# Feed-forward stage of a fused two-layer block: transposes from X itself, reordered products, and the last group's norm in two halves

## The diff under test

The staging copy `fs4` is gone: TensorE transposes from X and waits for the tiles' norms itself. The transposition of a group (`up_T`) is apart from its products (`up`) and is issued before the step that precedes them. The last attention step on TensorE is cut into three pieces; its head sums stand before down 0, its output product behind it. The two sides of ScalarE and GpSimd follow that order. The last group's second product is written half to one PSUM bank and half to another, with a signal for each half, and its sum, norm and store are done in two halves. The loops of the stage are unrolled.

```diff
-            def stage_group(g, par):
-                if not (num(g) and g < 2):
-                    pool.wait_ge(f_tr, g - 1)
+            def residual(g):
+
+                pool.wait_ge(x_ready, LN_XA1 + GT * (g + 1))
+                if g >= 2:
                     pool.wait_ge(lny_s, LN_FFN + g - 1)
-                pool.tensor_copy(fs4[:, par, :, :], tile(X, GT * g, GT)).then_inc(f_xs, 1)
-                pool.tensor_tensor(fr4[:, par, :, :], tile(X, GT * g, GT), mid(bpr, GT), ALU.add).then_inc(f_xs, 1)
-
-            pool.wait_ge(x_ready, LN_XA1 + GT)
+                pool.tensor_tensor(fr4[:, g % 2, :, :], tile(X, GT * g, GT), mid(bpr, GT), ALU.add).then_inc(f_xs, 1)
+
             pool.wait_ge(ld_ffn, 16 * 8)
-            stage_group(0, 0)
+            residual(0)
+            residual(1)
             at(xa1, NT - 1)
-            pool.wait_ge(x_ready, LN_XA1 + 2 * GT)
-            stage_group(1, 1)
             at(xa1, NT)
-            pool.wait_ge(x_ready, LN_FFN)
-            for g in range(G):
+            for g in range(G - 1):
                 if g + 2 < G:
-                    stage_group(g + 2, g % 2)
+                    residual(g + 2)
                 ln_rstd(LN_FFN + g, g % 2, GT)
+            ln_rstd(LN_FFN + 3, 1, 2)
+            ln_rstd(LN_FFN + 4, 0, 2)
...
+            copy_fx(0)
+            gelu(0)
+            copy_fx(1)
             at(xa1, NT - 1)
-            step(0, 1)
+            gelu(1)
+            copy_fx(2)
             at(xa1, NT)
-            with act.Fori(1, G // 2) as j:
-                step(j, 0)
-                step(j, 1)
+            gelu(2)
+            copy_fx(3)
+            gelu(3)
...
+            last = [bank[:, b, :].rearrange("p (j n) -> p j n", j=GT) for b in (7, 0)]
+            dve.wait_ge(f_o, G)
+            dve.wait_ge(f_xs, G)
+            dve.wait_ge(x_ready, LN_FFN + 2)
+            ln_stats(LN_FFN + 3, 1, last[0][:, 0:2, :], fr4[:, 1, 0:2, :], 2)
+            ln_norm(LN_FFN + 2, 0, 2 * GT, GT)
+            dve.wait_ge(f_o, G + 1)
+            dve.wait_ge(x_ready, LN_FFN + 3)
+            ln_stats(LN_FFN + 4, 0, last[1][:, 2:4, :], fr4[:, 1, 2:4, :], 2)
+            ln_norm(LN_FFN + 3, 1, 3 * GT, 2)
+            ln_norm(LN_FFN + 4, 0, 3 * GT + 2, 2)
...
+            def up_T(g):
+                pe.wait_ge(x_ready, LN_XA1 + GT * (g + 1))
+                if g == 0:
+                    pe.wait_ge(a_qk, 2 * NT)
+                    pe.wait_ge(a_v, 2 * NT)
+                else:
                     pe.wait_ge(f_xT, g)
                 for j in range(GT):
-                    ins = pe.transpose(bank[:, 0, P * j:P * j + P], fs4[:, par, j, :], I)
+                    ins = pe.transpose(bank[:, 0, P * j:P * j + P], X[:, GT * g + j, :], I)
                 ins.then_inc(f_tr, 1)
+
+            def up(g):
                 pe.wait_ge(f_xT, g + 1)
...
                 for j in range(GT):
                     for c in range(FC):
-                        ins = MM(bank[:, 6 + par, P * j:P * j + P], hT[:, par, c, P * j:P * j + P], w2T[:, c, :], start=(c == 0), stop=(c == FC - 1))
-                ins.then_inc(f_o, 1)
...
+                        ins = MM(bank[:, 0 if g == G - 1 and j >= 2 else 6 + g % 2, P * j:P * j + P], hT[:, g % 2, c, P * j:P * j + P], w2T[:, c, :], start=(c == 0), stop=(c == FC - 1))
+                    if j == GT - 1 or (g == G - 1 and j == 1):
+                        ins.then_inc(f_o, 1)
...
+            up_T(0)
+            up(0)
+            up_T(1)
             at(xa1, NT - 1)
-            up(1, 1)
-            at(xa1, NT)
-            pe.wait_ge(a_ptc, 8 * NT)
-            for g in range(G):
-                down(g, g % 2)
-                if g + 2 < G:
-                    up(g + 2, g % 2)
+            up(1)
+            up_T(2)
+            last_heads()
+            last_heads_T()
+            down(0)
+            last_output()
+            up(2)
+            up_T(3)
+            down(1)
+            up(3)
+            down(2)
+            down(3)
```

More of the change, by code:

```diff
@@ L36 @@
 ROUND = 12582912.0
-LN_MAMBA, LN_XA0, LN_MOE, LN_RET, LN_XA1, LN_FFN, LN_END = 0, 4, 20, 36, 52, 68, 72
-OUT_DMAS = G
+LN_MAMBA, LN_XA0, LN_MOE, LN_RET, LN_XA1, LN_FFN, LN_END = 0, 4, 20, 36, 52, 68, 73
+OUT_DMAS = G + 1
 def build(nc, a, out):
@@ L212, in build @@
         amx = carve(8)
-        fs4 = carve(2 * GW).rearrange("p (b j n) -> p b j n", b=2, j=GT)
         fr4 = carve(2 * GW).rearrange("p (b j n) -> p b j n", b=2, j=GT)
@@ L390, in _ @@
             ot = out.rearrange("t p d -> p t d")
-            for g in range(G):
-                sp.wait_ge(x_ready, LN_FFN + g + 1)
-                sp.dma_start(ot[:, GT * g:GT * g + GT, :], X[:, GT * g:GT * g + GT, :]).then_inc(stored, 16)
+            for e, (t0, k) in enumerate(((0, GT), (GT, GT), (2 * GT, GT), (3 * GT, 2), (3 * GT + 2, 2))):
+                sp.wait_ge(x_ready, LN_FFN + e + 1)
+                sp.dma_start(ot[:, t0:t0 + k, :], X[:, t0:t0 + k, :]).then_inc(stored, 16)
             sp.wait_ge(stored, 16 * OUT_DMAS)
@@ L971, in _, with copy_fx, gelu @@
             steps(act, xa1, first=2, last=NT - 2)
-            def step(j, par):
-                g = 2 * j + par
+            def copy_fx(g):
                 act.wait_ge(f_tr, g + 1)
-                if not (num(g) and g < 2):
+                if g >= 2:
                     act.wait_ge(f_h, 4 * (g - 1))
-                act.copy(fxT[:, par, :], bank[:, 0, :]).then_inc(f_xT, 1)
+                act.copy(fxT[:, g % 2, :], bank[:, 0, :]).then_inc(f_xT, 1)
+            def gelu(g):
                 for c in range(FC):
                     act.wait_ge(f_h, 4 * g + c + 1)
-                    if c == 0 and not (num(g) and g < 2):
+                    if c == 0 and g >= 2:
                         act.wait_ge(f_o, g - 1)
-                    A(hT[:, par, c, :], bank[:, 2 + c, :], ACT.Gelu, bias=bfcr[:, c:c + 1]).then_inc(f_g, 1)
-            step(0, 0)
+                    A(hT[:, g % 2, c, :], bank[:, 2 + c, :], ACT.Gelu, bias=bfcr[:, c:c + 1]).then_inc(f_g, 1)
+            copy_fx(0)
+            gelu(0)
+            copy_fx(1)
             at(xa1, NT - 1)
-            step(0, 1)
+            gelu(1)
+            copy_fx(2)
             at(xa1, NT)
-            with act.Fori(1, G // 2) as j:
-                step(j, 0)
-                step(j, 1)
+            gelu(2)
+            copy_fx(3)
+            gelu(3)
         @block.vector
@@ L1407, in _ @@
             ln_norm(LN_XA1 + NT - 1, 1, NT - 1, 1)
[L1409 to L1412, removed]
+            for g in range(G - 1):
+                if g > 0:
+                    ln_norm(LN_FFN + g - 1, 1 - g % 2, GT * (g - 1), GT)
                 dve.wait_ge(f_o, g + 1)
[L1414 to L1417, removed]
+                dve.wait_ge(f_xs, g + 1)
+                ln_stats(LN_FFN + g, g % 2, bank[:, 6 + g % 2, :].rearrange("p (j n) -> p j n", j=GT), fr4[:, g % 2, :, :], GT)
+            last = [bank[:, b, :].rearrange("p (j n) -> p j n", j=GT) for b in (7, 0)]
[9 more added lines that the diff above has]
+            ln_norm(LN_FFN + 4, 0, 3 * GT + 2, 2)
         @block.tensor
@@ L1914, in _, with down @@
             steps(pe, xa1, first=2, last=NT - 2)
-            def up(g, par):
-                pe.wait_ge(f_xs, 2 * g + 1)
-                if not (num(g) and g == 0):
+            def up_T(g):
[4 more added lines that the diff above has]
+                else:
                     pe.wait_ge(f_xT, g)
                 for j in range(GT):
-                    ins = pe.transpose(bank[:, 0, P * j:P * j + P], fs4[:, par, j, :], I)
+                    ins = pe.transpose(bank[:, 0, P * j:P * j + P], X[:, GT * g + j, :], I)
                 ins.then_inc(f_tr, 1)
+            def up(g):
                 pe.wait_ge(f_xT, g + 1)
+                if g == 0:
+                    pe.wait_ge(a_sub, 4 * NT)
                 for c in range(FC):
-                    if not (num(g) and g == 0):
+                    if g > 0:
                         pe.wait_ge(f_g, 4 * (g - 1) + c + 1)
-                    MM(bank[:, 2 + c, :], w1T[:, P * c:P * c + P], fxT[:, par, :], start=True, stop=True).then_inc(f_h, 1)
-            def down(g, par):
+                    MM(bank[:, 2 + c, :], w1T[:, P * c:P * c + P], fxT[:, g % 2, :], start=True, stop=True).then_inc(f_h, 1)
+            def down(g):
                 pe.wait_ge(f_g, 4 * g + 4)
-                if not (num(g) and g < 2):
+                if g == 0:
+                    pe.wait_ge(a_po, 2 * NT)
+                    pe.wait_ge(a_ptc, 8 * NT)
+                if g >= 2:
                     pe.wait_ge(lny_s, LN_FFN + g - 1)
@@ L1935, in down, with last_heads, last_heads_T, last_output @@
                     for c in range(FC):
-                        ins = MM(bank[:, 6 + par, P * j:P * j + P], hT[:, par, c, P * j:P * j + P], w2T[:, c, :], start=(c == 0), stop=(c == FC - 1))
-                ins.then_inc(f_o, 1)
[L1938 to L1941, removed]
-            at(xa1, NT - 1)
```

(28 more changed lines are left out.)

## The program it belongs to

```python
def _L1_ffn_ref(hidden_states, W_fc, b_fc, A_fc, B_fc, W_proj, b_proj, A_proj, B_proj):
    # qat_lora_linear: x @ fake_quant_int8(W).T + b + 2 * (x @ A.T) @ B.T
    h = qat_lora_linear(hidden_states, W_fc, b_fc, A_fc, B_fc)        # 128 -> 512
    h = jax.nn.gelu(h, approximate=False)
    h = qat_lora_linear(h, W_proj, b_proj, A_proj, B_proj)            # 512 -> 128
    return h
...
x = _layernorm(x + _L1_xattn_ref(x, ctx_1024, ctx_1024, ...), axis=-1)
x = _layernorm(x + _L1_ffn_ref(x, ...), axis=-1)
return x
```

## The kernel as it stood

| what | value |
|---|---|
| time, median of 3 runs | 1026.3 us (1021.9 to 1030.15) |
| profiled execution, its own time | 1028.89 us |
| its span | 1027.1 us |
| mean granted clock of TensorE | 0.902 of full speed |
| TensorE busy (matmul) | 855.1 us, 83% |
| VectorE, ScalarE, GpSimd busy | 76%, 51%, 54% |
| span, last two of 40 slices, TensorE busy | 7 tenths and 5 tenths |
| chain that ended last | TensorE 33%, VectorE 26%, issue 17%, GpSimd 16%, ScalarE 6% |

### Its profile

How to read it: one execution, slowest core, us unless ns; L and a number is a source line. 1 busy time by engine, 2 the same in 40 slices (tenths; PEclk the granted TensorE clock), 3 DMA queues, 4 the chain that set the end, 5 groups by cost and what they waited for, 6 DMA issues and landing times.

```text
span 1027.1 us, 16113 instructions
## 1 busy us (share of the span) xinstructions
PE 855.1 (83%) x5450; PEld 513.9 (50%) x5458; DVE 778.5 (76%) x1174; ACT 528.5 (51%) x1050; POOL 550.0 (54%) x456
## 2 busy tenths in 40 slices
PE   6949798988799985788888779998768858999775
PEld 3314343333566662223222238998546646777554
DVE  3756889988899974789989966996558974788623
ACT  3756666753577762667766743211213224677641
POOL 0345978973223222689988987774235532233222
PEclk9968999999999997779879969998869958899899
DMA  4200000000000000000000032101000000000001
GB/s 129 65 1 0 1 0 1 0 1 5 15 18 14 17 2 0 1 0 0 1 0 0 2 101 65 50 1 32 2 0 0 1 6 5 8 10 8 1 8 34
DMA packets 23330, 15.55 MB, mean 15 GB/s; under 512 B 9209, under 2 KB 19678, under 8 KB 23150
## 3 DMA queue, kind: packets, MB, share of 16 engines
q1 hardware_dynamic: 22846, 14.35, 5.3%
q10 hardware_dynamic: 432, 0.53, 0.1%
HBM read 13.81 MB, written 1.05 MB: 14 GB/s over the span
## 4 chain that ended last, share of the span: by engine, by line
PE 33%; DVE 26%; issue 17%; POOL 16%; ACT 6%; DMA 1%; DVEq 0%; ACTq 0%; POOLq 0%; another core or an unknown queue 0%; SPq 0%
POOL slots L498 4%; PE bank L1542 4%; POOL spare L511 3%; DVE X L1019 3%; POOL arena L503 3%; PE bank L1615 3%; DVE arena L1089 3%; PE bank L1684 3%; DVE arena L1158 2%; DVE spare L1089 2%; DVE slotsT L1089 2%; DVE arena L1160 2%; POOL spare L515 2%; PE bank L1928 2%; PE bank L1813 2%
## 5 line engine op out<-in xcount | busy, mean ns | idle before, releaser
L478 POOL TENSOR_TENSOR arena<-arena,hm 128x480 f32<-128x480 f32 x32 | 31.6, 986 | 132.1 <-ACT arena L820 132.1
L403 POOL TENSOR_SCALAR lnve<-lnmv 128x1 f32<-128x1 f32 (+1 forms) x72 | 22.1, 307 | 146.6 <-DVE lnmv L1012 146.6
L1158 DVE TENSOR_REDUCE arena<-bank 128x8 f32<-128x960 f32 x64 | 73.7, 1152 | 25.2 <-PE bank L1615 20.3
L428 POOL TENSOR_TENSOR arena<-slots,arena 128x2048 f32<-128x2048 f32 x16 | 72.0, 4521 | 36.5 <-ACT slots L749 23.6
L1703 PE MATMUL bank<-phiT,xT 128*128 128x512 f32 x128 | 79.8, 710 | 12.5 <-ACT xT L847 11.8
L697 ACT ACTIVATE bank<-arena 128x508 f32<-128x508 f32 (+1 forms) x128 | 83.1, 686 | 9.0 <-DVE slotsT L1089 3.7
L799 ACT COPY arena<-bank 120x512 f32<-120x512 f32 x128 | 69.9, 606 | 31.6 <-PE bank L1636 31.1
L503 POOL TENSOR_TENSOR arena<-slotsT,mxp 128x2048 f32<-128x2048 f32 x16 | 72.4, 4525 | 22.6 <-DVE mxp L1223 22.6
L1729 PE MATMUL bank<-slots,X 128*128 128x512 f32 x128 | 76.6, 753 | 7.2 <-POOL slots L498 5.0
L1089 DVE TENSOR_TENSOR_SCAN arena<-bank,arena 128x1024 f32<-128x1024 f32 x32 | 71.8, 2277 | 12.9 <-ACT bank L697 10.6
L1160 DVE TENSOR_TENSOR arena<-bank,arena 128x960 f32<-128x960 f32 x64 | 74.1, 1157 | 2.2
(11 more groups left out here) (257 smaller groups left out, 2171.8 us busy)
## 6 DMA issues: line engine op xcount, KB each, us to landing
rC<-in_ctx SPq DMA_DIRECT2D x32, 60.0 KB, 1.8
arena<-in_x SPq DMA_DIRECT2D x4, 256.0 KB, 2.9
arena<-in_c_decay SPq DMA_DIRECT2D x1, 1024.0 KB, 5.1
out<-X SPq DMA_DIRECT2D x4, 256.0 KB, 2.3
rC<-in_mask_Bx1xSxS_ik SPq DMA_DIRECT2D x16, 60.0 KB, 1.9
arena<-in_L_attn_W_in ACTq DMA_DIRECT2D x1, 256.0 KB, 3.5
arena<-in_L_attn_conv_w ACTq DMA_DIRECT2D x1, 256.0 KB, 4.3
arena<-in_L_ffn_W_fc SPq DMA_DIRECT2D x1, 256.0 KB, 2.8
```

The source lines that it names most:

```text
L1158: RED(m.rearrange("p b h n -> p b (h n)"), s, AX.X, ALU.max).then_inc(a_max, 1)
```

## Timing with the edit

Faster: a run takes 1.5% less time than it did.

The changed kernel takes 1011.47 us (median of 4 runs, 1009.43 to 1017.01), the kernel before 1028.22 us (4 runs, 1021.9 to 1032.43). The ratio is 0.9852, with a 95% interval of 0.9815 to 0.989: faster by 1.5%. The profiled execution took 1012.85 us, its span is 1011.1 us, at a mean granted clock of 0.909.

What follows compares the result with a forecast made beforehand. TensorE with its waits was taken to bound the stage: 8.0 us less in its stretch and 5.0 less in the tail, so 1026.3 - 13.0 gives 1013.3; with handover slippage 1014 us was likeliest, range 1009 to 1020.

Steps and rivals of the forecast that it cites:

- What bounds the stage: Last stage: TensorE bounds it, but with waits, over 47.8 us from 967.0 to 1014.8.
- Staging copies: Before transposes, TensorE waits 2.47 and 1.48 us for GpSimd's staging copy, which the change takes out.
- Clock: First group's transposes and first product: half-speed clock after 2.47 us idle costs 2.7 us; shorter idle should keep it up.
- The danger that the forecast named: Denser products: half clock through the whole 32 us of products would cost 32 us and end near 1045 us.
- Where TensorE's last product ended: End of TensorE's old stretch: last product ends at 1014.8, where VectorE starts the last sum, 47.8 us after 967.0.
- The halves: Behind the last product: halves, with group 2's measuring done under that product, give 7.3 us instead of 12.3, 5.0 less.
- The new stretch itself: TensorE from 967.0 to its last product: 32.0 + 4.5 + 1.6 + 1.7 = 39.8 us, 8.0 less, if the clock stays up.
- The waits: TensorE's remaining waits: about 1.0 us for the first group's copy by ScalarE, 0.7 for VectorE's division in the last heads.
- The work: TensorE's four groups: 32.0 us, with transposes 0.66, first product 3.70 and second 3.6 to 3.7 each.
- The tail behind it: Last product to end: 7.3 us, from 1.3 waiting for group 2's norm, 1.3 stats, 1.4 power, 0.6 norm, 2.7 store.
- The last tile's norm: Last attention tile: its output lies about 2.5 us ahead of its norm, and up(2), group 2's products, covers that.

## Looking back

### Why the forecast of a gain came true, and which of its terms did not

The forecast was 13.0 us less than 1026.3 us, given as 1014 us with a range of 1009 to 1020; the changed kernel took 1011.47 us. The main cause is that TensorE no longer waits for GpSimd's staging copy (7.0 us before), nor runs the first products at half clock behind the first of these waits (2.7 us). With the direct transposes as the only change, the stage (from the end of attention step 14 on TensorE to the end of the profile's span) went from 60.1 to 50.1 us, 9.9 of the 15.1 us that the whole change took from it. The rest of the change but the halves, above all the new order of the products, took 3.4 us more (50.1 to 46.7); of these, 2.0 are three waits for ScalarE's copy and 0.35 the wait for the last attention output. The last group's halves took 1.7 us (46.7 to 45.0).

- **What bounds the stage: right.** The forecast held TensorE with its waits to be the bound. After the change TensorE is busy for 29.2 of the 30 us from 974 to 1004.
- **Staging copies: right in kind, and the list was short.** The forecast named the waits of 2.47 and 1.48 us ahead of the first two groups' transposes; there were four, 7.0 us in all. The two others (1.56 and 1.53 us) came because GpSimd's copies of groups 2 and 3 stood behind VectorE's sum of an earlier group. The kernel before with its four copies only issued earlier lost the three later waits: its stage took 53.6 us. So removing the 0.6 us copy was one way of getting rid of these waits, and issuing it in time another. The first copy, too, was late by its place, behind the norm of an attention tile for which GpSimd waited 5.76 us; putting it ahead of that norm was not tried.
- **Clock: right.** The forecast put 2.7 us on a half-speed clock after the idle stretch and expected full clock without it. Before, the granted clock was 0.72 on the mean from 966 to 978 us, the lower of its two levels (1.2 GHz) from about 969 to 976; after the change it was 1.00, the upper one (2.4 GHz). With 20 unused transposes put into the first wait of the kernel before, and nothing else changed, the first products took 3.70 instead of 5.98 us and the stage 57.2 instead of 60.1 us. The Trainium skill, in "TensorE: Matmul & The Clock Gate", Part 1, says that the throttled state is the default and that activity releases it; by that rule, the filled wait should keep the clock up, and the trace agrees (1.00 from 962 to 1009 us). The danger that the forecast named, a clock that falls during the denser products, did not come: it was 1.00 from 974 to 1004 us. Nor had it fallen during products before; it fell in the idle stretch ahead of the first transposes.
- **Where TensorE's last product ended: wrong.** The forecast took 1014.8 us, the start of VectorE's last sum but one (group 2's), as the end of the last product, and set a new stretch with four second products (each group's 32 products of 128x128) beside an old one that held three. Before, TensorE's last product ended at 1018.4 us. So TensorE's part was forecast to shrink by 8.0 us and did by 13.3 (51.35 to 38.0 us). The account of the old stretch seemed to add up because the fourth second product counted in it, 3.6 us, stood in for the two waits that were not seen, 3.1 us.
- **The halves: mis-sized by the same slip.** The forecast compared 7.3 us behind the new last product with 12.3 us behind group 2's, and called the 5.0 us between them the worth of the halves. Measured from one event, from the start of group 2's sum to the end, it is 12.3 before and 10.5 us after; with the halves alone undone the stage took 46.7 instead of 45.0 us. One slip moved the 3.6 us of a second product out of the first part's gain and into the second's, so it cancels in the sum: without it the forecast reads 11.6 + 1.4 = 13.0, where 13.3 and 1.7 were measured. That the total was untouched is luck of the arithmetic, not a reading of the rows. It was luck too that the kernel before measured 1028.22 us beside the changed one and not 1026.3: the gain of the medians was 16.8 us, and 1.9 of the 3.8 us by which 13.0 falls short are hidden by that.
- **The new stretch itself: 39.8 us forecast, 38.0 measured.** The waits were as forecast (1.05 us for ScalarE's first copy, 0.68 for VectorE's division: 1.7). The work was smaller: 30.4 instead of 32.0 us for the four groups. From the start of one row to the start of the next, the transposes behind running products took 0.44 and not 0.66 us, and the first products (4 of 128x512) took 3.53 us in groups 0 and 1 and 3.44 in groups 2 and 3, not 3.70. The last heads and output took 1.4 instead of 1.6 us. The tail behind it took 7.0 us against 7.3.
- **The last tile's norm: right.** The last attention tile's norm was to be covered by group 2's products: its output ended at 986.1 us, its X was written by 988.5, and the transposes that need it started at 989.4.

Of the device times, 16.8 us lie between the medians and 15.1 us between the stages. The remainder is small beside the spread of the kernel before (1021.9 to 1034.7 us), so it isn't laid to the change. The parts above are differences between single traces, and the 2.7 us of half clock are those of one trace: in two others with nearly the same idle stretch it cost 1.5 and 1.4 us.

### What to carry to other kernels

Before summing a pipeline's end, fix one event that both kernels have (here the end of one step on one engine) and check by a count of instructions that the same work lies behind it on both sides. A short copy on a helper engine is priced by the wait of the engine that needs it and by what it is queued behind, not by its own length: look for the program order that holds it back before taking it out. An idle stretch of the matmul engine can be paid for twice, in the wait and in the clock behind it (here 2.5 us and then 2.7), so the first stage after a hand-over deserves to be read on its own.

### What the runs showed that was not expected

Nearly the same idle stretch gave low clocks of different length. With 2.47 us idle in the kernel before, the clock fell 0.4 us before the first transposes began and stayed at half for about 6.8 us, which cost 2.7 us in these rows (1.09 and 5.98 us instead of 0.66 and 3.70). With 2.39 us idle when the copy was put back into the changed kernel, it fell only 1 us after work had begun again and for about 3.4 us, which cost 1.5 us; with 2.48 us idle and the copies early, it fell 0.7 us after work had begun, again for about 3.4 us, and the first products took 5.09 us, 1.4 more than at full clock. Idle stretches of 1.0 us a little apart (in the changed kernel, at 962.5 and 966.7 us) left the clock at 1.00. Why the length differs was not tried.

Products issued behind others with no wait between them take less time than their rows say, as one row begins before the row ahead has ended: four transposes show 0.60 to 0.66 us, but the next row starts 0.44 us after theirs when TensorE did not stop ahead of them. In a stage without waits that alone was 0.2 us for each hand-over.
